# Linear attention in a four-layer kernel: the keys' bias on TensorE, one masked block moved off VectorE, queries' steps a slot sooner

### What is the reference?

```python
def _feat(x):
    return jax.nn.elu(x) + 1.0          # = max(x, 0) + exp(min(x, 0))

Q = (queries @ Wq + bq).reshape(N, Lq, H, -1)     # queries: the layer norm of x
Kp = (keys @ Wk + bk).reshape(N, keys.shape[1], H, -1)   # keys, values: the context
V = (values @ Wv + bv).reshape(N, values.shape[1], H, -1)
Q_lin, K_lin = _feat(Q), _feat(Kp)
# for every token, with q, k, v of this token:
#   Si = Si + outer(k, v) per head;  Zi = Zi + k
#   Vi = (q @ Si) / (q * Zi + 1e-6)
out = V_lin.reshape(N, Lq, -1) @ Wo + bo
```

### What was edited?

The keys' bias is no longer added by VectorE into a tile `ksum`. TensorE starts the keys' bank with a matmul of ones with a matrix `BK`, which holds the bias in three bf16 rows that sum to it, and adds the projection on top. The minimum (VectorE) and the maximum with zero (ScalarE) read the bank directly. In slot 5 the even block goes to ScalarE and GpSimd like the odd ones, so VectorE does seven blocks a group and the other two nine. The queries' exponential, their sum and their two fp16 parts are each done a slot sooner; the projection of the output of the group before is issued in slot 5 in place of slot 4; the keys' exponential stays in slot 4, their maximum goes to slot 3. GpSimd takes the layer norm's power ahead of the masks of slot 5. Preparing `BK` is done once, at the end of VectorE's preparation of the later layers.

```diff
+FULL4 = 5
...
-        ksum = sb("ksum", [T, GB, D])
+        bkcut = sb("bkcut", [T, D], BF16); BK = sb("BK", [128, D], BF16); ONES = sb("ONES", [128, T], BF16)
...
+        def by_vector(g, slots):
+            return g * 7 + slots - (slots > FULL4)
+
+        def by_scalar(g, slots):
+            return g * 9 + slots + (slots > FULL4)
...
 # ScalarE
+                def keys_max():
                     act.wait_ge(S["k3_min"], n + 1)
                     if not known(n, 1):
                         act.wait_ge(S["k3_phi"], n)
-                    nc.scalar.activation(zmax["k"], ksum[:, :, :].rearrange("t b d -> t (b d)"), ACT.Relu)\
-                      .then_inc(S["k3_max"], 1)
+                    nc.scalar.activation(zmax["k"], M1[:, :], ACT.Relu).then_inc(S["k3_max"], 1)
...
                 for p in range(8):
                     if g is not None:
+                        if p == FULL4:
+                            weights_out("p4b_even", 2 * p)
+                        weights_out("p4b_odd", 2 * p + 1)
...
                     if p == 1:
                         queries_max()
+                        queries_exp()
                         values_high()
                     if p == 2:
-                        queries_exp()
+                        q_hi()
                     if p == 3:
-                        q_hi()
+                        keys_max()
                     if p == 4:
-                        k_exp()
+                        keys_exp()
...
 # GpSimd
                 for p in range(8):
+                    if p == 5 and n is not None:
+                        power(n + (LN3 + 1))
                     if g is not None:
-                        pool.wait_ge(S["p4_cp"], g * 8 + (p + 1))
+                        if p == FULL4:
+                            pool.wait_ge(S["p4_cp"], by_scalar(g, p) + 1)
+                            mask_causal(E4[2 * p % NE4]).then_inc(S["p4_aP"], 1)
+                        pool.wait_ge(S["p4_cp"], by_scalar(g, p + 1))
                         mask_causal(E4[(2 * p + 1) % NE4]).then_inc(S["p4_aP"], 1)
-                    if p == 2 and n is not None:
+                    if p == 1 and n is not None:
                         phi_q()
...
-                    if p == 5 and n is not None:
-                        power(n + (LN3 + 1))
...
 # VectorE, once
+                v.memset(ONES[:, :], 1.0)
+                v.memset(BK[:, :], 0.0)
+                step(v.tensor_copy(bkcut[:, :], bk1[:, :]))
+                v.tensor_copy(BK[0:1, :], bkcut[0:1, :])
+                step(v.tensor_tensor(bk1[:, :], bk1[:, :], bkcut[:, :], ALU.subtract))
+                step(v.tensor_copy(bkcut[:, :], bk1[:, :]))
+                v.tensor_copy(BK[32:33, :], bkcut[32:33, :])
+                step(v.tensor_tensor(bk1[:, :], bk1[:, :], bkcut[:, :], ALU.subtract))
+                v.tensor_copy(BK[64:65, :], bk1[64:65, :]).then_inc(S["prep_rest"], 1)
...
 # VectorE, for each group
-                def keys_biased():
-                    dve.wait_ge(S["k3_ps"], n + 1)
-                    if not known(n, 1):
-                        dve.wait_ge(S["k3_max"], n)
-                    v.tensor_tensor(ksum[:, :, :], M1[:, :].rearrange("t (b d) -> t b d", b=GB),
-                                    bk1[:, :].unsqueeze(1).broadcast_to([T, GB, D]), ALU.add).then_inc(S["k3_sum"], 1)
-
                 def keys_min():
-                    dve.wait_ge(S["k3_sum"], n + 1)
+                    dve.wait_ge(S["k3_ps"], n + 1)
                     if not known(n, 1):
                         dve.wait_ge(S["k3_exp"], n)
-                    v.tensor_scalar_min(zmin["k"], ksum[:, :, :].rearrange("t b d -> t (b d)"), 0.0)\
-                     .then_inc(S["k3_min"], 1)
+                    v.tensor_scalar_min(zmin["k"], M1[:, :], 0.0).then_inc(S["k3_min"], 1)
...
                 for p in range(8):
-                    if g is not None:
+                    if g is not None and p != FULL4:
                         weigh(p)
...
                     if p == 3 and n is not None:
-                        keys_biased()
+                        queries_low()
                         keys_min()
                     if before and p < 2:
                         invert(u, 2 * p, 2 * p + 2)
-                    if p == 4 and n is not None:
-                        queries_low()
...
 # TensorE
                 def keys():
                     pe.wait_ge(S["q3_max"], n + 1)
                     pe.wait_ge(S["q3_min"], n + 1)
-                    project_by_token(u, Wk1, "k3_ps")
+                    if known(n, 1):
+                        pe.wait_ge(S["prep_rest"], 2)
+                    mm(M1[:, :], ONES[:, :], BK[:, :].unsqueeze(1).broadcast_to([128, GB, D]), start=True, stop=False)
+                    for b in range(GB):
+                        last = mm(M1[:, cols_of(b)], ctxg[u][:, cols_of(b)], Wk1[:, :], start=False, stop=b == GB - 1)
+                    last.then_inc(S["k3_ps"], 1)
...
-                    if p == 4 and not known(g, 1):
+                    if p == 5 and not known(g, 1):
                         linear_out(g - 1, GROUPS if n is None else n + 1)
```

More of the change, by code:

```diff
@@ L600, in q_hi @@
                                          scale=SCALE1).then_inc(S["q3_hi"], 1)
-                def k_exp():
+                def keys_max():
                     act.wait_ge(S["k3_min"], n + 1)
@@ L605, in k_exp, with keys_exp @@
                         act.wait_ge(S["k3_phi"], n)
-                    nc.scalar.activation(zmax["k"], ksum[:, :, :].rearrange("t b d -> t (b d)"), ACT.Relu)\
-                      .then_inc(S["k3_max"], 1)
+                    nc.scalar.activation(zmax["k"], M1[:, :], ACT.Relu).then_inc(S["k3_max"], 1)
+                def keys_exp():
                     nc.scalar.activation(zexp["k"], zmin["k"], ACT.Exp).then_inc(S["k3_exp"], 1)
@@ L635, in values_high, with weights_out @@
                                          ACT.Identity, bias=cols[:, 4:5]).then_inc(S["v3_hi"], 1)
+                def weights_out(scored, c):
+                    act.wait_ge(S[scored], g * 8 + (c // 2 + 1))
+                    if not (known(g, 1) and c < NE4):
+                        act.wait_ge(S["p4_pv"], g * 16 + (c + 1 - NE4))
+                    nc.scalar.copy(E4[c % NE4].rearrange("s i t -> s (i t)"), RING[c % 4][:, :]).then_inc(S["p4_cp"], 1)
                 def queries_exp():
@@ L1214, in values_low, with keys_min @@
                      .then_inc(S["v3_lo"], 1)
-                def keys_biased():
+                def keys_min():
                     dve.wait_ge(S["k3_ps"], n + 1)
                     if not known(n, 1):
-                        dve.wait_ge(S["k3_max"], n)
-                    v.tensor_tensor(ksum[:, :, :], M1[:, :].rearrange("t (b d) -> t b d", b=GB),
-                                    bk1[:, :].unsqueeze(1).broadcast_to([T, GB, D]), ALU.add).then_inc(S["k3_sum"], 1)
-                def keys_min():
-                    dve.wait_ge(S["k3_sum"], n + 1)
-                    if not known(n, 1):
                         dve.wait_ge(S["k3_exp"], n)
-                    v.tensor_scalar_min(zmin["k"], ksum[:, :, :].rearrange("t b d -> t (b d)"), 0.0)\
-                     .then_inc(S["k3_min"], 1)
+                    v.tensor_scalar_min(zmin["k"], M1[:, :], 0.0).then_inc(S["k3_min"], 1)
                 def queries_low():
@@ L1669, in queries_values @@
                     else:
-                        pe.wait_ge(S["k3_sum"], n)
+                        pe.wait_ge(S["k3_min"], n)
+                        pe.wait_ge(S["k3_max"], n)
                     mm(M1[:, :], Wq1[:, :], xnT[:, :], start=True, stop=True).then_inc(S["q3_ps"], 1)
@@ L1700, in scores @@
                     if not (known(g, 1) and p < 2):
-                        pe.wait_ge(S["p4_aD"], g * 8 + (p - 1))
-                        pe.wait_ge(S["p4_cp"], g * 8 + (p - 1))
+                        pe.wait_ge(S["p4_aD"], by_vector(g, p - 1))
+                        pe.wait_ge(S["p4_cp"], by_scalar(g, p - 1))
                     place_scores(ug, p)
@@ L1707, in weigh_keys @@
                         b, i = m // 4, m % 4
-                        pe.wait_ge(S["p4_aP" if m % 2 else "p4_aD"], g * 8 + (pair + 1))
+                        if m == 2 * FULL4:
+                            pe.wait_ge(S["p4_aP"], by_scalar(g, pair) + 1)
+                        elif m % 2:
+                            pe.wait_ge(S["p4_aP"], by_scalar(g, pair + 1))
+                        else:
+                            pe.wait_ge(S["p4_aD"], by_vector(g, pair + 1))
                         if m == 0:
@@ L1748, in linear_out @@
                 pe.wait_ge(S["p4_o"], g + 1)
-                pe.wait_ge(S["k3_sum"], keys_read)
+                pe.wait_ge(S["k3_min"], keys_read)
+                pe.wait_ge(S["k3_max"], keys_read)
                 if known(g, 1):
```

### What does the profiler show before the change?

How to read it: one execution, slowest core, us unless ns; L and a number is a source line. 1 busy time by engine, 2 the same in 40 slices (tenths; PEclk the granted TensorE clock), 3 DMA queues, 4 the chain that set the end, 5 groups by cost and what they waited for, 6 DMA issues and landing times. The chain is left out here.

```text
span 608.2 us, 16527 instructions
## 1 busy us (share of the span) xinstructions
PE 502.3 (83%) x5874; PEld 288.7 (47%) x5874; DVE 471.0 (77%) x1283; ACT 398.5 (66%) x949; POOL 350.0 (58%) x508
## 2 busy tenths in 40 slices
PE   3778888888785888998989885877788767999996
PEld 1445555555562543443434333555555544555553
DVE  4577878888656739889797975899999988677663
ACT  3335787787858547897978775767666753565551
POOL 6754656666545718788887893677776763100100
PEclk9965999999966779999999986999999977999999
DMA  7365322333001000000000003333333200000001
GB/s 207 82 141 161 80 51 57 89 91 75 5 1 39 1 1 1 1 2 1 2 0 2 0 2 86 88 89 88 86 78 72 68 25 2 18 17 26 26 17 36
DMA packets 30301, 29.07 MB, mean 48 GB/s; under 512 B 4312, under 2 KB 26768, under 8 KB 30240
## 3 DMA queue, kind: packets, MB, share of 16 engines
q1 hardware_dynamic: 28272, 25.84, 16.9%
q0 software_dynamic: 1104, 2.23, 1.6%
q10 hardware_dynamic: 864, 0.20, 0.2%
HBM read 9.11 MB, written 2.10 MB: 18 GB/s over the span
## 5 line engine op out<-in xcount | busy, mean ns | idle before, releaser
L798 POOL TENSOR_SCALAR_AFFINE_SELECT Eq<-Eq 128x512 f32<-128x512 f32 x128 | 81.5, 660 | 69.9 <-ACT Eq L490 69.7
L490 ACT ACTIVATE Eq<-PB 128x512 f32<-128x512 f32 x128 | 69.6, 600 | 31.8 <-PE PB L1430 31.7
L723 POOL TENSOR_TENSOR rstd<-veps,halfneg 128x4 f32<-128x4 f32 x33 | 34.0, 1029 | 78.2 <-DVE veps L897 76.1
L984 DVE TENSOR_REDUCE rowmax<-PA 128x4 f32<-128x512 f32 x86 | 57.1, 685 | 24.7 <-PE PA L1421 14.6
L562 ACT ACTIVATE Eq<-PO,G 128x128 f32<-128x128 f32 x256 | 69.3, 394 | 8.2 <-PE PO L1601 8.2
L829 POOL TENSOR_TENSOR Eq<-Eq 128x512 f32<-128x512 f32 x48 | 59.9, 1272 | 7.0 <-ACT Eq L562 6.6
L369 ACT ACTIVATE xn<-X,shift,rstd 128x128 f32<-128x128 f32 (+1 forms) x132 | 54.3, 487 | 10.9 <-POOL shift L725 10.6
L1463 PE MATMUL PO<-Eq,Vpad 128*32 128x128 f32 x1024 | 48.4, 305 | 10.3 <-ACT Oraw L475 8.7
L1133 DVE SCALAR_TENSOR_TENSOR X<-PA,G,X 128x128 f32<-128x128 f32 x160 | 43.2, 341 | 10.1 <-PE PA L1601 9.9
L1133 DVE SCALAR_TENSOR_TENSOR X<-PB,G,X 128x128 f32<-128x128 f32 x160 | 43.0, 339 | 0.9 <-PE PB L1601 0.4
L984 DVE TENSOR_REDUCE rowmax<-PO 128x4 f32<-128x512 f32 x42 | 28.8, 685 | 10.7 <-PE PA L1421 10.6
(11 more groups left out here) (325 smaller groups left out, 1511.2 us busy)
## 6 DMA issues: line engine op xcount, KB each, us to landing
Kst<-KS SPq DMA_DIRECT2D x64, 128.0 KB, 2.7
Qst<-QS SPq DMA_DIRECT2D x64, 128.0 KB, 2.7
ctxg<-in_ctxT SPq DMA_DIRECT2D x17, 256.0 KB, 2.9
out_x<-X SPq DMA_DIRECT2D x8, 256.0 KB, 2.3
We<-in_We POOLq DMA_DIRECT2D x1, 1280.0 KB, 10.1
X<-in_x SPq DMA_DIRECT2D x2, 256.0 KB, 4.3
Qst<-mT SPq DMA_DIRECT2D x32, 8.0 KB
k<-in_k POOLq DMA_DIRECT2D x1, 256.0 KB, 4.5
```

Source lines behind the costliest of these rows:

```text
L490: nc.scalar.activation(Eq[c % NE][:, :, :].rearrange("s q t -> s (q t)"), PB[c % 2][:, :], ACT.Exp)\
L723: g_.tensor_tensor(rstd[:, :], veps[:, :], halfneg[:, :], ALU.pow).then_inc(S["ln_pow"], 1)
L798: g_.affine_select(out=Eq[c % NE][:, :, :], in_=Eq[c % NE][:, :, :], compare_op=ALU.is_ge, fill=0.0, base=0, pattern=[[0, QUADS], [1, T]], ...
L984: v.reduce_max(rowmax[:, b, i, :], PA[c % 3][:, :].rearrange("t (q s) -> t q s", q=QUADS), AX.X)\
```

### How long did it take before?

| what | value |
|---|---|
| time, median of 3 runs | 611.06 us |
| the profiled execution | 610.1 us, span 608.2 us |
| PE busy | 502.3 us (83%) |
| DVE busy | 471.0 us (77%) |
| ACT busy | 398.5 us (66%) |
| POOL busy | 350.0 us (58%) |

### What did the forecast say?

The prediction took VectorE to bound the linear attention. About 0.85 us saved in each of eight groups, 6.8 us, and 0.3 us charged for preparing the bias gave 611.06 - 6.8 + 0.3 = 604.6 us, 8 times in 10 from 600.0 to 611.0.

### Faster or slower?

Slower: a run takes 1.4% more time than it did.

The kernel after took 618.23 us, the median of 4 runs (617.47 to 623.17). Beside it the kernel before took 610.15 us (608.18 to 613.27). The ratio is 1.0144, with a 95% interval of 1.0106 to 1.0182: slower by 1.4%, where faster by 1.1% was forecast. The profiled execution after took 617.47 us, with a span of 615.6 us.

A forecast was written before the change was run, and what follows sets the result against it.

The forecast's parts named there:

- VectorE bounds the linear attention: Linear attention: in 25 us shown VectorE is busy 23.79 us, TensorE 19.75, GpSimd 19.33, ScalarE 17.59.
- VectorE loses 1.35 us of work in each group: Linear attention: one masked eviction (0.67 us) and the keys' bias add (0.68 us) leave VectorE; at most 10.8 us in all.
- 0.3 to 0.6 us of the 1.35 would be lost in waits: Each group: the keys' feature map and sums come no sooner while VectorE gets to them sooner; 0.3 to 0.6 us off.
- about 0.85 us would become time: Linear attention: what is left of 1.35 us a group after the waits, times eight groups, 6.8 us.
- checked GpSimd only by its share: Each group: GpSimd masks one more block, 0.65 us for the select alone, and by share still fits into 15.2 us.
- the way in which the time ends on the other side: GpSimd's late sixth-slot masks delay TensorE's weighing and VectorE's scores, say 2 us a group, 616 us; no chance of its own.
- that rival: The strongest way to the other side: GpSimd's late sixth-slot masks hold up TensorE's weighing; 616 us, no chance of its own.
- The deduction for the keys' minimum behind the queries' low part: Each group: the keys' minimum now follows the queries' low part, so the keys' sums come no sooner; 0.3 to 0.6 us.
- The preparation of the bias: At about 205 us: some 3 us more for VectorE, ahead of an idle time of 4.12 us; 0.3 us charged.

### Why was the prediction wrong?

The prediction said that VectorE bounds the linear attention. For the kernel before this read the profile rightly: VectorE worked for 16.18 us of a group of 16.54.

It said that VectorE loses 1.35 us of work in each group. It lost 2.0 us (16.18 to 14.16): 1.35 us for the two operations, and more than had been counted, because others got shorter, the queries' low part alone by 0.48 us (below).

It said that 0.3 to 0.6 us of the 1.35 would be lost in waits and that about 0.85 us would become time, 6.8 us over eight groups. This step failed. At full clock the group went from 16.54 us to 16.53 and 17.09 us in turn, so it gained nothing and lost 0.27 us in the mean. (The middle of its own deduction leaves 0.9 us, 7.2 in all; that slip of 0.4 us changes nothing.) The prediction had checked GpSimd only by its share: with one more block it would still fit into 15.2 us. It does, with 12.49 us of work in 16.5. But GpSimd stands in a ring of waits. The chain of waits of the kernel after shows one turn of it:

```profile
406.74 0.18 POOL phiK L869
...
407.99 1.01 POOL rstd L737
...
409.99 0.20 POOL Eq L727
410.19 0.78 POOL Eq L729
...
411.02 0.43 PE PO L1742 x8
...
411.94 0.57 PE PO L1742 x16
412.51 0.59 PE M L1328 x4
...
414.00 1.07 PE M L1689 x2
...
417.17 1.30 POOL phiQ L861
```

It goes from GpSimd's sum of the keys over the power and two masks to TensorE's weighing, the transposes and the projection of the next queries, and back to GpSimd with their sum. Between the last two rows lie VectorE's minimum of the queries (0.75 us) and two operations of ScalarE (0.69 and 0.62 us). VectorE's evictions are no part of the ring. The moved block put one more copy and mask into this ring, and that took back all that VectorE had gained. With the moved block's select on GpSimd cut short, and nothing else, which leaves most of that block unmasked, the group fell from 16.53 to 16.00 us and the kernel took 608.95 us, 0.9942 of before. With the block moved alone, in the kernel before, the time was 1.0072 of before (1.0053 to 1.0091), slower although VectorE had less to do.

The prediction named the way in which the time ends on the other side: GpSimd's late masks of slot 5 hold up TensorE's weighing. This is what happened, but not with its size. It put 2 us on every group, which gave 616 us; that 618.23 us were measured near this is in part luck, as the terms were others. Measured are two waits of 0.5 us in each group, which by themselves leave its length at full clock where it was; 0.5 us more at every second group, where the turn of TensorE's loop now seems to stand in the path (no run isolates it); and the falls of the clock, for which the prediction had no term. In two groups TensorE's clock fell to 1.2 GHz during or after these waits, and they took 19.09 and 18.59 us. With TensorE given 0.45 us more of work in each group, in the same place (the scores of two slots computed twice) there was no fall in the trace, the groups at full clock were as long, and the kernel took 1.0034 of before in place of 1.0144. The stage of the kernel after was 6.2 us longer than before in the profiled executions; with the additional work it was 4.1 us shorter again. So about 4.1 of the 6.2 us are the clock's.

The power ahead of the masks was seen by the prediction only as part of that rival. With it put behind the masks again, and the block still moved, the kernel took 611.70 us, 0.9992 of before. Two groups at full clock took 33.6 us as they did after, and no clock fell in the trace; so by these traces what the early power costs beside the moved block is the falls. The four kernels that have the bias on TensorE and the sooner steps, by their ratio to the kernel before:

| GpSimd's power | even block of slot 5 on VectorE | on ScalarE and GpSimd |
|---|---|---|
| behind the masks | 0.9944 | 0.9992 |
| ahead of the masks | 0.9944 | 1.0144 |

The main cause, then: one masked block more on GpSimd, behind the power, just before TensorE's weighing needs it. By these ratios the block costs 0.5% with the power behind the masks and 2.0% with the power ahead (1.0144 against 0.9944). With that block alone given back to VectorE, and all else of the change kept, the kernel took 608.96 us, 0.9944 of before (0.9911 to 0.9977).

The deduction for the keys' minimum behind the queries' low part, 0.3 to 0.6 us a group, can't be told apart from the rest. What the bias on TensorE and the sooner steps bring together is 0.2 to 0.6 us a group at full clock (15.98 to 16.33 us against 16.54) and 3.4 us in all (0.56% of 612.2 us), with the block and the power as before or with the block alone given back. So even without the moved block the gain is half of the 6.8 us forecast. The preparation of the bias, for which 0.3 us were charged, can't be seen: the first queries' minimum came at 363.4 us after and 362.2 us before, but at 359.6 to 364.7 us in kernels that share this preparation.

Three things stay open. The two kernels with the block back on VectorE also had falls of the clock in two groups (17.04 and 16.87 us); what set them off there is not known. What holds the group at 16.0 us, where two different kernels meet, is not known. And each kernel has one trace, so how many falls its other executions had isn't known either: the share of the clock in the measured ratios is argued from the traces and from the run with the scores computed twice.

### What carries over to other kernels?

When work moves off the engine that is full, the share of the engine that receives it says little; ask which wait the moved piece comes to stand in front of, and follow it around the loop to the next group. A piece more in a queue and another piece put ahead of it can cost more together than one by one: here 0.5% and nothing by themselves, and 2.0% together. And where TensorE is half idle in a stretch, half a microsecond of additional waiting can cost 1.5 to 2.5 us by its clock: look at the granted clock of each group, and not at the mean of the span, which was 0.923 before and 0.933 after.

### What did the runs show of the hardware?

In the kernel after the granted clock fell in stretches in which TensorE was never long idle, but busy for 1.39 of 3 us (426 to 429 us) with waits of about 0.5 us between. The same stretch came in other groups without a fall: busy for 1.42 of 3 us from 461.1 to 464.1 us, at a clock of 1.00. What decides between the two isn't shown. The Trainium skill, "TensorE: Matmul & The Clock Gate", section "HAM oscillation — how this bites in real kernels", tells of a kernel whose TensorE goes back to the low clock again and again while it waits between short pieces of work. There the waits are for transfers and longer than the work between them; here they are of 0.5 us. The trace agrees only in that the clock falls again in the middle of a loop, which cost some 4.1 us of 617.

What looks like the turn of TensorE's loop over pairs of groups showed as time, though no run isolates it: from TensorE's weighing of the odd block of slot 5, its last step in slot 7, to the next scores (starts 462.69 and 463.67 us) there are 0.98 us where the loop turns, against 0.52 us (446.15 and 446.67 us) in the middle of it. In the kernel before, where TensorE ran ahead of its waits, the groups were equally long.

```profile
462.69 0.43 PE L1742 MATMUL PO<-Eq,Vpad 128*32 128x128 f32 x8 [0.52 <-POOL Eq L729]
463.67 0.40 PE L1347 MATMUL PB<-Qst,Kst 32*128 32x128 f16 x8 [0.55 <-issue]
```

VectorE's low part of the queries took 1.16 us in the kernel before, while GpSimd's addition of the output's bias (449.17 to 450.62 us) was under way, and 0.68 us after, where it ran before that addition. The Trainium skill, "SBUF — State Buffer", section "SBUF: two separate sides", says that VectorE's operations with two inputs in SBUF and an operation of GpSimd that reads SBUF keep each other out for a whole instruction. The traces agree: the operation takes 1.16 us in both kernels with the old place of it (before, and the block moved alone) and 0.68 us in all six with the new; in the first two groups of the kernel before (368.12 and 384.30 us), where GpSimd's addition didn't run ahead of it, it took 0.69 us too. The other side shows as well: after, a small operation of GpSimd that began at 438.69 us, while the low part ran (438.57 to 439.25 us), took 0.63 us in place of 0.20. The prediction didn't count this.

The bias by TensorE was cheap: the matmul of the ones with the three bf16 rows took 0.39 us over 512 columns.
